# GpSimd takes over loads and stores, near blocks go through ScalarE, history units move on TensorE

## The edit

GpSimd's queue now issues the store of a leaf's new rows (`store_u`) and the load of the history sums (`load_sums`), which the sync queue did; `store_o` stands at the leaf's end. The near blocks of the gram matrix came in 32 transfers per leaf, straight into a block diagonal tile; now 8 transfers bring them in compact form (into memory shared with `near_t`) and 16 ScalarE instructions per leaf spread them (`near_blocks`), each scaled by a column that is one for its head's partitions. On TensorE the 16 history units stood as 0, 0, 1, 2, 2, 2, 3, 3 after the eight steps of the first half, with 3 between the near products and the last near turn. Now they stand as 0, 0, 0, 1, 2, 2, 2, 3 after the steps of the first half, none among the near work, and 5 and 1 after the first two steps of the second half.

```diff
-    UNITS_AFTER = (0, 0, 1, 2, 2, 2, 3, 3)
+    UNITS_AFTER = (0, 0, 0, 1, 2, 2, 2, 3, 1, 1, 0, 0, 0, 0, 0, 0)
     UNITS_NEAR = UNITS - sum(UNITS_AFTER)
...
+        own_head = m.sb("p2_own_head", [P, H])
         near_t = m.sb("p2_near_t", [DH, BG, H, HALF])
+        near_c = near_t[:].rearrange("p b h e -> p (b h e)")[:, 0:BG * 2 * C].rearrange("p (b s) -> p b s", b=BG)
...
             def load_near(at):
 
                 c, g = divmod(at, GR)
-                if at:
-                    pool.wait_ge(near_mm, at * BANKS)
-                for h in range(H):
-                    for f in range(2):
-                        e0 = f * C + HALF
-                        pool.dma_start(near_g[h * HALF:(h + 1) * HALF, :, f, h, :],
-                                       gram_dram[g * BG:(g + 1) * BG, c, c * C:c * C + HALF, h, e0:e0 + HALF]
-                                       .rearrange("b r e -> r b e")).then_inc(near_g_in, DMA)
+                pool.wait_ge(x_done, at * BANKS)
+                for b in range(BG):
+                    pool.dma_start(near_c[:, b, :], gram_dram[g * BG + b, c, c * C:c * C + HALF]
+                                   .rearrange("r h e -> h r e")).then_inc(near_c_in, DMA)
+
+            def load_sums(at):
+
+                c, g = divmod(at, GR)
+                pool.wait_ge(o_out[g], (c + 1) * DMA)
+                if c + 1 < ROUNDS:
+                    pool.wait_ge(kept[g], (c + 1) * 2)
+                for half in range(2):
+                    seqs = slice(half * ZB * H, (half + 1) * ZB * H)
+                    for i in range(NS):
+                        pool.wait_ge(z_out[i], (at * (BG // NS) + (half + 1) * (ZB // NS)) * DMA)
+                    pool.dma_start(zo[g][seqs].rearrange("p f s i -> p (f s) i"), sums_dram[g, seqs]).then_inc(zo_in[g], DMA)
+
+            def store_u(at):
+
+                c, g = divmod(at, GR)
+                for half, rows in ((0, zo[g][:, 0, 1:1 + HALF, :]), (1, w[g][:, 1 + HALF:, :])):
+                    r0 = c * C + half * HALF
+                    pool.dma_start(hist_dram[g, r0:r0 + HALF].rearrange("r p i -> p r i"), rows).then_inc(u_saved[g], DMA)
...
             for at in range(LEAVES):
                 c, g = divmod(at, GR)
-                if at:
-                    store_o(at - 1)
                 send_rows(at)
                 if at + 1 < LEAVES:
                     load_half(at + 1, 0)
                     load_near(at + 1)
-                    pool.wait_ge(leaf_done, at + 1)
+                if 0 < at <= ROUNDS * GR:
+                    load_sums(at - 1)
+                pool.wait_ge(leaf_done, at + 1)
+                if c < ROUNDS:
+                    store_u(at)
+                if at + 1 < LEAVES:
                     load_half(at + 1, 1)
+                store_o(at)
...
         @block.sync
...
-                sp.wait_ge(leaf_done, at + 1)
-                sp.dma_start(by_seq(g, c * C, HALF), zo[g][:, 0, 1:1 + HALF, :]).then_inc(u_saved[g], DMA)
-                sp.dma_start(by_seq(g, c * C + HALF, HALF), w[g][:, 1 + HALF:, :]).then_inc(u_saved[g], DMA)
                 sp.wait_ge(u_saved[g], (c + 1) * 2 * DMA)
...
-                sp.wait_ge(o_out[g], (c + 1) * DMA)
-                if c + 1 < ROUNDS:
-                    sp.wait_ge(kept[g], (c + 1) * 2)
-                for half in range(2):
-                    seqs = slice(half * ZB * H, (half + 1) * ZB * H)
-                    for i in range(NS):
-                        sp.wait_ge(z_out[i], (at * (BG // NS) + (half + 1) * (ZB // NS)) * DMA)
-                    sp.dma_start(zo[g][seqs].rearrange("p f s i -> p (f s) i"), sums_dram[g, seqs]).then_inc(zo_in[g], DMA)
...
         @block.tensor
...
-                for s in range(HALF):
+                for s in range(C):
+                    if s == HALF:
+                        pe.wait_ge(near_g_made, at + 1)
+                        near_product(at, 0)
+                        near_turn(at, 0)
+                        near_product(at, 1)
+                        near_turn(at, 1)
                     own_rows(at, s)
-                    while u < min(units, sum(UNITS_AFTER[:s + 1])):
+                    past = sum(UNITS_AFTER[:s + 1]) + (UNITS_NEAR if s >= HALF else 0)
+                    while u < min(units, past):
                         history(at - 1, u)
                         u += 1
-                pe.wait_ge(near_g_in, (at + 1) * 2 * H * DMA)
-                near_product(at, 0)
-                near_turn(at, 0)
-                near_product(at, 1)
-                while u < units:
-                    history(at - 1, u)
-                    u += 1
-                near_turn(at, 1)
-                for s in range(HALF, C):
-                    own_rows(at, s)
...
         @block.scalar
...
+            def near_blocks(at):
+
+                act.wait_ge(near_c_in, (at + 1) * BG * DMA)
+                if at:
+                    act.wait_ge(near_mm, at * BANKS)
+                own = near_c.rearrange("p b (f s) -> p b f s", f=2)[:, :, :, HALF:]
+                for h in range(H):
+                    last = nc.scalar.activation(near_g[:, :, :, h, :], own, ACT.Copy, scale=own_head[:, h:h + 1])
+                last.then_inc(near_g_made, 1)
...
-                for s in range(HALF):
+                for s in range(C):
+                    if s == HALF:
+                        near_rows(at, 0)
+                        near_rows(at, 1)
                     made = past(s, made)
-                    while (b + 1) * UB <= min(units, sum(UNITS_AFTER[:s + 1])):
+                    while (b + 1) * UB <= min(units, sum(UNITS_AFTER[:s + 1]) + (UNITS_NEAR if s >= HALF else 0)):
                         batch_row(at - 1, b)
                         b += 1
-                near_rows(at, 0)
-                near_rows(at, 1)
-                while b * UB < units:
-                    batch_row(at - 1, b)
-                    b += 1
-                for s in range(HALF, C):
-                    made = past(s, made)
+                    if s == HALF + 3 and at + 1 < LEAVES:
+                        near_blocks(at + 1)
```

More of the change, by code:

```diff
@@ L439, in recurrence @@
     CHAINS = 4
-    UNITS_AFTER = (0, 0, 1, 2, 2, 2, 3, 3)
+    CLEARED = 5 + 2 * NTURN
+    UNITS_AFTER = (0, 0, 0, 1, 2, 2, 2, 3, 1, 1, 0, 0, 0, 0, 0, 0)
     UNITS_NEAR = UNITS - sum(UNITS_AFTER)
@@ L475, in recurrence @@
         near_in = [m.sem(f"p2_near_in{i}") for i in range(2)]
-        near_g_in = m.sem("p2_near_g_in")
+        near_c_in = m.sem("p2_near_c_in")
+        near_g_made = m.sem("p2_near_g_made")
         near_mm = m.sem("p2_near_mm")
@@ L733, in _ @@
             load_gram(0, 1)
+            load_near(0)
+            nc.gpsimd.memset(ident[:], 0.0).then_inc(cleared, 1)
+            nc.gpsimd.memset(own_head[:], 1.0).then_inc(cleared, 1)
+            pool.wait_ge(cleared, 2)
+            nc.gpsimd.affine_select(out=ident[:], in_=ident[:], compare_op=ALU.not_equal, fill=1.0, base=0,
+                                    pattern=[[-1, P]], channel_multiplier=1).then_inc(cleared, 1)
+            nc.gpsimd.affine_select(out=own_head[:], in_=own_head[:], compare_op=ALU.is_ge, fill=0.0, base=0,
+                                    pattern=[[-HALF, H]], channel_multiplier=1).then_inc(cleared, 1)
+            pool.wait_ge(cleared, 4)
+            nc.gpsimd.affine_select(out=own_head[:], in_=own_head[:], compare_op=ALU.is_ge, fill=0.0, base=HALF - 1,
+                                    pattern=[[HALF, H]], channel_multiplier=-1).then_inc(cleared, 1)
             for i in range(NTURN):
@@ L736, in _ @@
                 nc.gpsimd.memset(gcol[i][:], 0.0).then_inc(cleared, 1)
[L737 to L743, removed]
+            pool.wait_ge(cleared, CLEARED)
             for at in range(LEAVES):
                 c, g = divmod(at, GR)
-                if at:
-                    store_o(at - 1)
                 send_rows(at)
@@ L761, in _ @@
                     load_gram(c + 1, g)
-            store_o(LEAVES - 1)
             for g in range(GR):
                 pool.wait_ge(o_out[g], DMA * NCHUNK)
-            for i in range(NS):
-                pool.wait_ge(z_out[i], GR * ROUNDS * (BG // NS) * DMA)
         @block.sync
@@ L771, in by_seq @@
                 return hist_dram[g, r0:r0 + n].rearrange("r p i -> p r i")
-            sp.wait_ge(cleared, 2 * NTURN + 3)
+            sp.wait_ge(cleared, CLEARED)
             for at in range(ROUNDS * GR):
@@ L810, in _ @@
                     load_rows(u, 0, rows)
-                sp.wait_ge(o_out[g], (c + 1) * DMA)
-                if c + 1 < ROUNDS:
-                    sp.wait_ge(kept[g], (c + 1) * 2)
-                for half in range(2):
-                    seqs = slice(half * ZB * H, (half + 1) * ZB * H)
-                    for i in range(NS):
-                        sp.wait_ge(z_out[i], (at * (BG // NS) + (half + 1) * (ZB // NS)) * DMA)
```

(22 more changed lines are left out.)

## The computation

```python
def step(St, inp):
    kt, qt, vt, at, bt = inp
    Sk = jnp.einsum('bhij,bhj->bhi', St, kt)
    err = Sk - vt
    Sn = at[..., None] * St - (bt[..., None] * err)[..., None] * kt[:, :, None, :]
    ot = jnp.einsum('bhij,bhj->bhi', Sn, qt)
    return (Sn, ot)
_, outs = jax.lax.scan(step, S0, (tfirst(k), tfirst(q), tfirst(v), tfirst(a), beta.transpose(1, 0, 2)))
```

## Where the time went without the edit

| what | value |
|---|---|
| median of 3 runs | 3041.19 us (3038.26 to 3052.78) |
| time of the profiled execution | 3051.64 us |
| span of its profile | 3050.0 us |
| TensorE / VectorE / ScalarE / GpSimd busy over the span | 68% / 61% / 35% / 39% |
| data moved, mean rate | 457.64 MB, 150 GB/s |
| granted TensorE clock, mean | 0.821 of full speed |

### Profiler output for the unedited kernel

The page is one execution under the profiler, slowest core; times in us unless marked ns, Lnnn a source line. Parts: engine busy times, 40 slices in busy tenths (PEclk is TensorE's granted clock), DMA queues, the critical chain, the costliest instruction groups (busy, mean ns, idle before and its releaser), DMA issues. The chain is left out here.

```text
span 3050.0 us, 41308 instructions
## 1 busy us (share of the span) xinstructions
PE 2080.3 (68%) x12114; PEld 1426.5 (47%) x12114; DVE 1852.3 (61%) x4462; ACT 1056.3 (35%) x2356; POOL 1183.0 (39%) x1443
## 2 busy tenths in 40 slices
PE   8999999966766666556556446599967553479700
PEld 4555555534555554444345335578733331157600
DVE  5777777767776677776667548545537482023234
ACT  2555555534444444444334234222300100112200
POOL 1444444446443333333333323244444217311175
PEclk8999999987787787787777777799989565579955
DMA  3666666663677788999999993422221602048732
GB/s 93 121 121 121 120 121 121 121 148 71 155 189 176 198 210 222 232 243 240 245 241 251 263 281 82 155 76 76 77 83 33 218 11 71 1 144 264 219 101 84
DMA packets 680751, 457.64 MB, mean 150 GB/s; under 512 B 309583, under 2 KB 625790, under 8 KB 674312
## 3 DMA queue, kind: packets, MB, share of 16 engines
q1 hardware_dynamic: 550891, 314.96, 40.9%
q0 software_dynamic: 50080, 96.70, 11.8%
q10 hardware_dynamic: 79616, 44.06, 5.0%
HBM read 245.54 MB, written 207.77 MB: 149 GB/s over the span
## 5 line engine op out<-in xcount | busy, mean ns | idle before, releaser
L918 ACT ACTIVATE p_diag_o<-p_ident,p_gd 128x128 f32<-128x128 f32 x1152 | 361.7, 389 | 509.2 <-PE p_ps_o L874 483.2
L384 DVE SCALAR_TENSOR_TENSOR p_y<-p_ps_proj,p_w,p_y 128x508 f32<-128x508 f32 (+2 forms) x576 | 416.0, 741 | 115.4 <-ACT p_y L298 101.8
L874 PE MATMUL p_ps_o<-p_ws,p_diag_o 128*128 128x128 f32 x1792 | 327.3, 340 | 128.4 <-DVE p_ws L620 80.0
L726 POOL DMA_DIRECT2D p_near_g<-gram x512 | 284.5, 565 | 289.3 <-PE p_ps_n L847 288.8
L874 PEld LDWEIGHTS p_ps_o<-p_ws,p_diag_o 128*128 128x128 f32 x1792 | 284.0, 240 | 200.6 <-DVE p_ws L620 101.8
L833 PE MATMUL p_ps_z<-p_turned,p_gcol 112*32 112x128 f32 x3584 | 159.6, 319 | 318.3 <-DMA p_turned<-history 318.2
L234 PE MATMUL p_ps_proj<-p_x,p_w 128*128 128x512 f32 x768 | 343.1, 597 | 2.7 <-ACT p_beta_t L289 2.7
L198 POOL TENSOR_TENSOR p_kq<-p_y,p_sig 128x512 f32<-128x512 f32 x128 | 162.2, 1271 | 377.6 <-ACT p_sig L309 376.9
L833 PEld LDWEIGHTS p_ps_z<-p_turned,p_gcol 112*32 112x32 f32 x3584 | 104.7, 126 | 382.4 <-DMA p_turned<-history 343.0
L570 DVE SCALAR_TENSOR_TENSOR p_zo<-p_ws,p_gd,p_zo 128x128 f32<-128x128 f32 x768 | 243.9, 351 | 3.8
L564 DVE TENSOR_TENSOR p_ws<-p_ws,p_dec 128x128 f32<-128x128 f32 (+2 forms) x192 | 119.0, 620 | 205.7 <-PE p_ps_o L874 205.7
(11 more groups left out here) (223 smaller groups left out, 3837.0 us busy)
## 6 DMA issues: line engine op xcount, KB each, us to landing
history<-p_hist SPq DMA_DIRECT2D x18, 2048.0 KB, 14.9
gram<-p_gram SPq DMA_DIRECT2D x64, 512.0 KB, 5.4
history_sums<-p_sums ACTq DMA_DIRECT2D x112, 256.0 KB, 5.5
p_zo<-history_sums SPq DMA_DIRECT2D x28, 1024.0 KB, 8.3
p_wgu<-in_wguT SPq DMA_DIRECT2D x64, 352.0 KB
decays<-p_dec SPq DMA_DIRECT2D x64, 256.0 KB, 2.3
beta_v<-p_bv SPq DMA_DIRECT2D x64, 256.0 KB, 2.5
p_dec<-decays POOLq DMA_DIRECT2D x32, 512.0 KB, 6.5
```

Source lines behind the costliest of these rows:

```text
L384: nc.vector.scalar_tensor_tensor(out=yv[:, :, s:], in0=pv[:, :, 0:T - s], scalar=par[j % 2][:, kind, TAPS - 1 - s:TAPS - s], in1=yv[:, :, ...
L726: pool.dma_start(near_g[h * HALF:(h + 1) * HALF, :, f, h, :], gram_dram[g * BG:(g + 1) * BG, c, c * C:c * C + HALF, h, e0:e0 + HALF] .rear ...
L874: nc.tensor.matmul(ps_o[s // 4 % 2][:, s % 4, :], diag_o[p // DO % NDO][:, p % DO, :], rows[:, r, :], start=(s % 4 == 0 and r == 0), stop= ...
L918: last = nc.scalar.activation(diag_o[n % NDO][:, p % DO, :], ident[:], ACT.Copy, scale=gd[g][:, r, s:s + 1])
```

## On the chip

About level: a run takes 0.47% less time than it did.

The changed kernel takes 3030.68 us (median of 14 runs, 3022.78 to 3044.5). The kernel before, beside it, took 3045.16 us (14 runs, 3033.32 to 3054.99). The ratio is 0.9953, with a 95% interval of 0.9935 to 0.9971: a gain of about 14 us where 60 us was forecast.

What follows compares the result with a forecast made beforehand. The prediction took waits for history unit loads as the bound, with transfers limiting late leaves. 36 us from 8 late and 36 us from 6 early leaves made about 70 us, cut to 60: 2981 us, range 2925 to 3030 us.

Steps and rivals of the forecast that it cites:

- late leaves: Recurrent stage, 8 leaves of about 75 us: each can lose 4 to 5 us before transfers bind, 36 us in all.
- The bound: Recurrent stage: VectorE waits for TensorE, TensorE for history unit loads, some 21 us a leaf; DMA share 0.92 limits late leaves.
- The earlier store: At a leaf's end: GpSimd issues the row store some 10 us sooner, so history units start up to 10 us sooner.
- early leaves: Recurrent stage, 6 leaves at DMA share 0.72: 9 us less 3 us of ScalarE work, 6 us each, 36 us.
- ScalarE's near blocks: Sixteen new ScalarE activations per leaf: about 5 us, of which 3 us show in an early leaf.
- The step that failed: Second half of the leaf: stalls from six units there cut the gain from about 70 us to 60 us.
- the near work no longer stands behind three units: TensorE's near work: counted with the earlier, later-placed units as taking 10 to 12 of 21 us a leaf by itself.
- The way to the other side: Leaf's end: late sums delay GpSimd's row store; with ScalarE exposed, about 2 us more per leaf, 3073 us; slower: chance 0.13.

## Afterwards

### Why the prediction was wrong

**Main cause.** The moves to GpSimd, with the near blocks through ScalarE, gain 68 us by themselves (2977.5 us beside 3045.56 us), and the new places of the history units give 53 us of it back, which leaves the 14 us measured. Without the moves the new places cost 25 us (3070.83 us). That much the runs show; how the places cost it is read from the traces. The placement works against the transfers, on which the late leaves wait. The units have three buffers. With six of the sixteen units behind all the near work, the three buffers stand full while TensorE does that work, and the sync queue has nowhere to load. In leaf 11 of the changed kernel it issued no load for 9 us, and the DMA share fell to 0.18 for 5 us, against no less than 0.66 in the same stretch with the moves alone. The time is then missing later: VectorE waited 10.03 us in the second half of that leaf for the units loaded too late. In the 14 leaves with history VectorE waits for TensorE's products of the rows in the second half for 136 us, against 33 us with the moves alone; the new places save 38 us at the near sums and 17 us in the first half against that. In leaves 7 to 14 together the changed kernel took 688.7 us and the moves alone 630.6 us, 58 us apart. The write-back of the scaled history also stands behind the late loads on the sync queue, and with it the old rows of the next leaf: over leaves 7 to 14 the first unit runs 20.4 us into the leaf on average, against 16.2 us with the moves alone. No run tests the step from full buffers to lost time by itself, for instance with a fourth buffer.

**The bound.** The prediction said that VectorE stands still for TensorE and TensorE for the unit loads. That holds in all traces. It also said that in late leaves, with the DMA engines busy for 0.92 of the time, the transfers limit the gain to 4 to 5 us a leaf; but a kernel with the moves alone reached a share of about 1.0 and 281 to 295 GB/s between 1400 and 1600 us, so there was more room than that.

**The earlier store.** The forecast was that GpSimd issues the store of a leaf's rows about 10 us sooner. It does in the late leaves: the store goes out at the leaf's end, where the sync queue had sent it 5 to 18 us later. In the early leaves there was little to win: in the kernel before the store came within 0.3 us of the start of leaves 1 to 4, and 1.4 and 2.2 us behind the start of leaves 5 and 6, yet the forecast took 9 us there as well, from the delay seen in one late leaf. Nor did the units start up to 10 us sooner in the changed kernel: in leaves 7 to 14 its first unit runs about 20.4 us into the leaf on average, as before. The moves also let the sync queue go on without waiting for all history sums: its next write-back goes out 26 to 31 us ahead of the leaf's end with the moves alone, against 14 to 17 us before. What that is worth by itself was not measured. With the moves alone late leaves became 7.5 us shorter each, early ones 3.3 us, where 4 to 5 and 6 us were forecast for moves and places together; 80 us in sum against the 72 forecast. Leaf 0 took back 11 us and the last leaf 2 us. That the sums are near each other is luck: the late leaves gave more than forecast, the early ones half of it, and the forecast had counted gains from the new places too.

**ScalarE's near blocks.** They were priced at 3 us in each early leaf. Sixteen take 4.8 us as estimated, but with the moves alone VectorE's second half shows 1.9 to 4 us of waits per leaf, no more than before the change (1.9 to 7.5 us). Their visible price is in leaf 0, where ScalarE makes the blocks before its first diagonals.

**The step that failed.** It was the sentence "I keep 60 us, since the six units in the second half bring some stalls there". The stalls were priced at 10 us. The new places, whose only loss in the forecast this was, cost 53 us net of all that they save. The prediction moreover counted it as a gain that "the near work no longer stands behind three units". But the three units that stood among the near work were behind the first near turn, which is what VectorE waits for, and only ahead of the last one, which it needs four steps later. With them in that place the near wait had already fallen from 140.3 to 99.1 us by the moves alone; the changed order took it to 59.5 us by leaving three units fewer in the first half. Deferring these three and the three of the near work costs 98 us when the ten others keep their steps (3075.29 us against 2977.5 us). With six deferred, the step later in the first half wins 45 us of that back (3030.68 us). With the six ahead of the last near turn instead of behind it the kernel took 3005.89 us, so about half of the loss (25 us) is due to the second half, and the other 28 us lie in the places that this kernel still shares with the changed one.

**The way to the other side.** It was named as late history sums that hold the next leaf. The waits for the sums came, but only 13.9 us in all, and GpSimd never issued the row store late for them; nor did that way come to the price. The late units cost through VectorE's waits in the second half (136 us against 33 us), behind a gap in the transfers in the middle of the leaf, which the prediction did not consider.

**A first explanation that fell.** After the result, the write-back of the scaled history was taken for what hid the gain. Cut to one row of each piece, with the older rows left unscaled, it speeds the kernel before by 80 us, yet the changed kernel with the same cut is no faster (2967.66 against 2965.69 us). The write-back is costly, but a gain that it alone held back would have shown there; two runs of each leave these figures rough.

**The gap in the transfers.** In leaf 11 of the changed kernel the sync queue, which waits for a free unit buffer, issued nothing between 1515.3 and 1524.4 us, and the share of the DMA engines fell to 0.18. The Trainium skill, "DMA: Bandwidth & Descriptors", section "Anatomy of one DMA", says that a semaphore wait happens on the issuing sequencer ahead of dispatch and that the DMA engines only work through their queues. The trace agrees. The dip repeats, with a mean share of 0.18 over seven leaves, 15 to 20 us behind the copy with which VectorE begins its work between the halves. The Trainium skill, "Perfetto Trace Analysis", section "Optimization Strategy", says that the same gap repeating on the engine that should be saturated can mean too few buffers. The trace fits that, but a fourth buffer was not tried.

**What stays open.** The moves alone (2977.5 us) and the kernel with ten units a step later and six ahead of the last near turn (3005.89 us) are 28 us apart; how that splits between the three more units deferred and the step later was not measured. Nor was the step later with thirteen units in the first half, which might gain there too. The share of the DMA engines from 15 to 25 us behind that copy is 0.32 to 0.42 in all four kernels with six units deferred, whose times go from 3005.89 to 3075.29 us, so the dip alone does not set the loss. The moves were run only as one bundle: which of the row store, the load of the sums and the near blocks in compact form gives how much of the 68 us is not shown.

### What to carry to other kernels

Where transfers set the pace, a consumer's place in the program is the place where its buffer is freed. Before moving it later, look at how long its ring of buffers stays full and what the DMA share does in that gap. A wait that disappears in one place is not yet saved: here the near wait fell by 81 us and the waits of the second half took it back. Where the bytes stay the same, see whether the rate over the whole stage has risen. And where a change bundles moves with a new order, price each alone: here one gained 68 us and the other gave back 53.

### What the runs showed that was not expected

Moving the row stores and the loads of the sums from the sync queue to GpSimd's, with the near blocks in compact form, brought 68 us, most of it in leaves in which the DMA engines were already busy for 0.85 to 0.94 of the time. Their rate rose from 242 to 254 GB/s to 281 to 295 GB/s between 1400 and 1600 us, at a share that went from 0.90 to 0.94 up to 1.0. So a share of 0.92 did not mean that only 8% was left. Why the rate at a given share rose as well is not shown.

The step order is worth more than its size suggests: with six units deferred, moving ten units one step later was a gain of 45 us, and two kernels that differ only in this and keep all work lie on both sides of the kernel before.
